# Two cross-attention and mixture-of-experts layers: layer 1's projection units are evacuated in the head that ends their product

## The edit

`DEFER` becomes false in layer 1 too. `with_evacuation` then yields a unit's evacuation right behind the part that ends its product, in the same head, and the `evacuated` list at the head's start is empty. In layer 0 (`NH` is 8) nothing changes. The buffers, the banks, and the number and shapes of all operations stay.

```diff
@@ -456,7 +456,7 @@
     UN = len(order)
     BANKS = 3
 
-    DEFER = NH > 8
+    DEFER = False
     bank_of = assign_banks(plan, BANKS)
     starts = [u for u, begin, _ in parts if begin == 0]
```

## The computation

```python
q = (x @ Wq + bq).reshape(B, N, H, hd).transpose(0, 2, 1, 3)
kv = (ctx @ Wkv + bkv).reshape(B, K, 2, H, hd).transpose(2, 0, 3, 1, 4)
k, v = (kv[0], kv[1])
attn = jnp.einsum('bhnd,bhkd->bhnk', q * SCALE, k)
attn = jax.nn.softmax(attn, axis=-1)
out = jnp.einsum('bhnk,bhkd->bhnd', attn, v)
out = out.transpose(0, 2, 1, 3).reshape(B, N, D)
return out @ Wproj + bproj
```

## The kernel as it stood

| quantity | value |
|---|---|
| time, median of 3 runs (range) | 3979.24 us (3973.47 to 3985.28) |
| the profiled execution: its time / its span | 3985.73 us / 3983.6 us |
| PE, DVE, ACT busy, share of the span | 92%, 63%, 51% |
| DVE busy from 3000 to 3100 us (layer 1's attention) | 78.22 us |
| ACT busy from 3000 to 3100 us | 60.18 us |
| DVE reading of a V unit (L937), mean | 684 ns |
| ACT exponential (L874), mean | 865 ns |

### One profiled run, no edit

One profiled execution on the slowest core, in us unless ns is written; L12 is line 12 of the kernel. 1 busy time (PEld: TensorE's weight loads), 2 busy tenths in 40 slices (PEclk: granted clock), 3 DMA queues, 4 the chain that ended last, 5 costly groups with the idle time before them and its releaser, 6 DMA issues. The chain is left out here.

```text
span 3983.6 us, 58721 instructions
## 1 busy us (share of the span) xinstructions
PE 3664.3 (92%) x22074; PEld 3381.2 (85%) x22074; DVE 2503.3 (63%) x4820; ACT 2022.0 (51%) x4025; POOL 226.5 (6%) x183
## 2 busy tenths in 40 slices
PE   7999999999999999883799999689999999998757
PEld 7899999989999999863799999679999999998546
DVE  5477777666666666646444444357777777777545
ACT  4455555555555555511354454346666666665234
POOL 0100000000000000020012112000000000000214
PEclk9999999999999999996899999899999999999769
DMA  6644444444443444232445444342323232321346
GB/s 202 201 142 142 143 141 141 142 141 122 120 116 112 111 113 114 59 106 75 145 125 137 129 135 134 97 158 69 101 70 101 68 101 77 93 72 35 94 146 160
DMA packets 275600, 467.03 MB, mean 117 GB/s; under 512 B 49104, under 2 KB 185424, under 8 KB 263032
## 3 DMA queue, kind: packets, MB, share of 16 engines
q1 hardware_dynamic: 262264, 443.43, 36.7%
q0 software_dynamic: 13056, 19.86, 2.8%
HBM read 290.35 MB, written 101.76 MB: 98 GB/s over the span
## 5 line engine op out<-in xcount | busy, mean ns | idle before, releaser
L68 PE MATMUL a_up<-c_hi,weights 128*128 128x362 f32 (+1 forms) x3072 | 858.6, 334 | 0.1
L874 ACT ACTIVATE a_probs<-a_sc,a_neg_max 100x722 f32<-100x722 f32 x501 | 433.1, 865 | 681.8 <-DVE a_neg_max L958 681.6
L68 PE MATMUL a_up<-weights,c_hi 128*121 128x512 f32 x2304 | 723.5, 395 | 0.0
L68 PEld LDWEIGHTS a_up<-c_hi,weights 128*128 128x128 f32 x3072 | 555.8, 189 | 1.5 <-DVE a_k_low L932 0.9
L68 PE MATMUL a_up<-c_lo,weights 128*128 128x362 f32 (+1 forms) x1536 | 503.6, 328 | 0.0
L68 PEld LDWEIGHTS a_up<-weights,c_hi 128*121 128x121 f32 x2304 | 422.1, 183 | 90.1
L68 PE MATMUL a_up<-weights,c_lo 128*121 128x512 f32 x1152 | 475.0, 412 | 13.1 <-PEq L108 11.4
L958 DVE TENSOR_REDUCE a_neg_max<-a_sc 100x1 f32<-100x722 f32 x501 | 452.7, 904 | 46.7 <-PE a_sc L802 46.5
L858 ACT ACTIVATE a_kx<-a_up,a_bk 128x362 fp32r<-128x362 f32 (+1 forms) x768 | 387.8, 561 | 123.8 <-PE a_up L68 123.6
L810 PE MATMUL a_tp<-ident,a_probs 100*121 100x100 f32 x3072 | 411.4, 271 | 22.4 <-DVE a_probs L950 21.9
L965 DVE TENSOR_TENSOR a_pt<-a_tp,a_pt 121x600 fp32r<-121x600 f32 x512 | 397.8, 777 | 37.2 <-ACT a_pt L880 28.4
(11 more groups left out here) (273 smaller groups left out, 6176.1 us busy)
## 6 DMA issues: line engine op xcount, KB each, us to landing
f_w_raw<-in_L_w SPq DMA_DIRECT2D x80, 1024.0 KB
c_hi<-ctx_parts SPq DMA_DIRECT2D x32, 1452.0 KB, 7.0
c_lo<-ctx_parts SPq DMA_DIRECT2D x32, 1452.0 KB, 12.0
a_q_in<-queries SPq DMA_DIRECT2D x512, 50.0 KB, 2.2
c_raw<-in_ctx_t SPq DMA_DIRECT2D x16, 1452.0 KB, 6.7
ctx_parts<-c_hi SPq DMA_DIRECT2D x16, 1452.0 KB, 5.0
ctx_parts<-c_lo SPq DMA_DIRECT2D x16, 1452.0 KB, 9.0
a_kx<-a_k_low SPq DMA_DIRECT2D x256, 90.5 KB, 2.2
```

Source lines behind the costliest of these rows:

```text
L68: last = nc.tensor.matmul(out, w, m, start=(first and n == 0), stop=(final and n == len(todo) - 1))
L874: nc.scalar.activation(probs[:, k % 2, 0:NK].rearrange("p (a n) -> p a n", a=2), scores_at(k, last)[0:NQ, :, 0:KH], ACT.Exp, bias=neg_max[ ...
```

## Expected

PE set the pace before; DVE's chain would become the pace. Per four heads, 2.6 us added less 1.2 us slack was taken as 1.3 us, over 64 groups about 80 us: 4060 us, range 4020 to 4105.

## Measured

Change in run time: +1.4%.

The changed kernel took 4038.56 us (median of 4 runs, 4036.41 to 4046.29), against 3980.99 us for the kernel before (median of 4, 3973.47 to 3985.28): a ratio of 1.014 with a 95% interval of 1.0125 to 1.0155, or 57.6 us more. The profiled execution has a span of 4034.3 us.

The account below looks back on a forecast made before the run.

Parts of the forecast that it names:

- TensorE sets the pace before, with DVE close behind: Layer 1's attention before the change: TensorE busy for the whole of every 100 us, DVE for 78.
- the low part was hidden in the wait for the exponential, and no longer is: DVE's chain: low part free behind the maximum, 0.52 us of wait left; afterwards ahead of the next maximum, where nothing hides it.
- the whole comes to 1.3 us in four heads, about 80 us: Layer 1's attention: 1.3 us more on 16.04 us per four heads, over 64 groups, about 80 us.
- the gross cost of the moved work: DVE's chain, four heads: K units, V units and waits for ACT together add 2.6 us before slack is taken off.
- The K low parts: DVE's chain, four heads: two K units add 0.58 us each, 1.2 us.
- Waiting for ACT's high part of two K units: DVE's chain, four heads: 0.2 us of waiting for ACT's high part, beside the two K units.
- The late V low parts: DVE's chain, four heads: one and a half V units add 0.6 us each, 0.9 us.
- the wait for ACT: Every second group, V unit ending early: scaling waits for ACT's reading behind the exponential, 0.60 us, on average 0.3 us.
- The slack set against it: DVE, four heads: 0.8 us of slack and about 0.4 us of small waits take 1.2 us off.
- the small waits: Inside DVE's chain, four heads: about 0.4 us of small waits, counted toward the 1.2 us taken off.
- the way to the other side: Strongest way to not slower: PE's scores run ahead, slack swallows moved work, 3980 us; chance within 0.3% 0.04, faster 0.02.
- Banks freed earlier: Part of the way to not slower: earlier freed banks even out the rest, ending at 3980 us.

## Review

### Why the prediction was right in its mechanism and too large in its size

**The main cause.** DVE goes from one row maximum to the next in a closed chain: maximum, wait for ACT's exponential, reciprocal, scaling, output in every second head, low part of the turned probabilities. The low part of a projection unit, DVE's read of it from PSUM, used to stand in the wait for the exponential, where it cost nothing. The change put it ahead of the next maximum. DVE's chain for four heads grew from 14.83 us (seen with no wait for TensorE when a third of its projection matmuls was left out of the kernel before) to 17.0 us, past TensorE's 16.04 us, and the kernel took 57.6 us more. A batch has fourteen units: two early V units, whose product ends in the first part of their head, and twelve late ones. With the readings of the twelve late ones moved alone, which leaves ACT's order as it was but for one swap in the last batch, the kernel took 4030.07 us against 3984.79; and cutting TensorE's projection work by a third in the changed kernel moved nothing (4042.02 us, ratio to before 1.0141).

**That TensorE sets the pace before, with DVE close behind: right.** With that third of the matmuls gone the kernel before got 61 us faster, and stopped there because DVE's chain bound, at 14.83 us for four heads; in some heads a K low part also waited for the move of an earlier one (18.5 us from 2700 to 3600 us, in part hidden in the wait for the exponential).

**That the low part was hidden in the wait for the exponential, and no longer is: right.** That wait was 0.52 us behind a K low part and is 1.02 us without it. In the head of an early V unit of the changed kernel DVE stood idle until 3025.24 for ACT's reading of that unit, although the row sums for the reciprocal behind it were there from 3024.72. The Trainium skill says in "PSUM — Partial Sum Buffer", section "Engine vs sequencer instructions", that VectorE's queue is strictly first in, first out; the trace agrees with that, by these 0.5 us.

**That the whole comes to 1.3 us in four heads, about 80 us: the term that was mis-sized is the gross cost of the moved work, put at 2.6 us.** It measured about 2.2, as 17.0 less 14.83:

- The K low parts were taken at their duration, 0.58 us each. The next operation starts 0.50 to 0.51 us after such a low part does (3031.30 to 3031.81, 3035.96 to 3036.46), so two cost 1.0 us and not 1.2.
- Waiting for ACT's high part of two K units was put at 0.2 us. It measured about 0.06. The head of a K unit with no output takes 3.90 us where one with no low part in the chain takes 3.33; of the 0.57 more, 0.51 is the low part, and the rest is that it starts 0.76 us after the turned probabilities do and not 0.70, just behind ACT's reading, which ends at 3031.27. In the next head ACT's reading ends at 3035.79, ahead of the low part at 3035.96.
- The late V low parts cost 0.60 us each, as put. The head of an early V unit takes 5.08 us, 1.04 more than the 4.04 of such a head with no low part in it (seen with a third of the matmuls left out of the kernel before); less the low part's 0.60, the wait for ACT costs 0.44 us, 0.2 us on average over the groups and not 0.3.

The slack set against it, 1.2 us in four heads, was right: 16.04 less 14.83 is 1.21, of which 0.81 are the waits for scores and 0.40 the small waits, for which the prediction had shown no row. 2.2 less 1.2 is the 1.0 us seen (17.0 less 16.04). The prediction's own subtraction is loose: 2.6 less 1.2 is 1.4, or 1.35 with unrounded terms, and it went on with 1.3. The rest of the error is the count: 64 groups were used, and about 60 carry the change, since the last batch has few units. 0.97 us x 60 is 58 us by the traces; 57.6 us was measured.

**That PE's scores run ahead far enough to swallow the moved work, ending at 3980 us (the way to the other side): true of a small dose only.** With the readings of the two early V units alone moved, a new wait of 1.51 us twice per batch cost nothing (3983.38 us against 3984.79). The full move exceeds the slack of DVE's chain: PE's scores were there ahead of every maximum after the change, and that did not help, since DVE was the slower one. Banks freed earlier had nothing to give: TensorE was already busy for 900.00 of 900 us before.

**How the parts add up.** The readings of the late units moved alone cost 45 us, those of the early V units alone nothing, both together 58. The early units cost only once DVE has no slack left to catch up in: four heads with such a unit take 16.63 us with the late ones moved alone and 16.95 with both.

### What to carry to other kernels

Find the chain that an engine repeats per tile and ask of each operation in it whether it stands in a wait or between waits: the same operation, at the same duration and with the same total load, is free in one place and at full price in the other. Before moving work along a second engine, compare the length of its chain, without waits for other work, with the pace of the engine that binds, pair by pair of steps and not as an average over a batch: here 14.8 us became 17.0 against 16.04, at a DVE that was idle for a fifth of the time. Price an added operation in such a chain by the distance of successive starts, not by its duration.

### What was not expected

TensorE's busy time hardly showed that it had stopped being the pace. It was busy for 900.00 of 900 us before and 893.00 after, while its matmuls fell by 5.5%; the weight loads, from 846.35 to 783.02 us, and their idle time in the waits view showed it. The Trainium skill says in "Perfetto Trace Analysis", section "Identifying the Most-Contended Engine", that the matmul busy share is not a good measure of how close TensorE is to its limit, and names the busy share of the weight loads as one to use instead. The traces agree: that share went from 94% to 87%, and to 72% with a third of the projection matmuls left out of the changed kernel, at an unchanged pace. But no busy share named what set the pace. After the change the weight loads' 87% still stood above DVE's 73%, and it was the chain through DVE and ACT that bound.

Slack carried over between pairs of heads in one direction only. Where DVE was late once, in the head of an early V unit, it caught up. With the readings of the late units alone moved, DVE was the slower engine in the heads of K units; TensorE did not get ahead there, and DVE waited 0.40 us for it at the end of the V heads that followed. Why is not settled by a run.
